# A three-layer cross-attention kernel: score matmuls put next to each other, GpSimd's and the DMA queue's order changed, and another order of the first steps

**Trace summary.** One profiled execution on the slowest core, in us unless ns is written; L12 is line 12 of the kernel. 1 busy time (PEld: TensorE's weight loads), 2 busy tenths in 40 slices (PEclk: granted clock), 3 DMA queues, 4 the chain that ended last, 5 costly groups with the idle time before them and its releaser, 6 DMA issues.

```text
span 414.4 us, 8328 instructions
## 1 busy us (share of the span) xinstructions
PE 381.4 (92%) x2800; PEld 283.9 (69%) x2800; DVE 253.6 (61%) x536; ACT 258.3 (62%) x507; POOL 201.4 (49%) x271
## 2 busy tenths in 40 slices
PE   4679999998999989799999999989999999999991
PEld 3456666675767767466666646868888888888871
DVE  1643457674766675645366668437877777777730
ACT  3534887786767787756776448244666666666630
POOL 5157997986899886720000002740144444444432
PEclk9968999999999999999999999998999999999998
DMA  7644899997899986742299997332133333333222
GB/s 223 175 76 104 187 232 172 216 202 176 180 193 153 223 186 122 177 71 64 84 334 375 386 361 240 130 123 87 28 51 53 51 55 52 53 51 53 26 26 25
DMA packets 99209, 59.85 MB, mean 144 GB/s; under 512 B 70592, under 2 KB 91968, under 8 KB 99168
## 3 DMA queue, kind: packets, MB, share of 16 engines
q1 hardware_dynamic: 94976, 54.01, 53.2%
q0 software_dynamic: 4192, 5.32, 8.3%
HBM read 28.87 MB, written 13.66 MB: 103 GB/s over the span
## 4 chain that ended last, share of the span: by engine, by line
PE 62%; ACT 10%; DVE 9%; DMA 6%; issue 6%; POOL 5%; SPq 1%; POOLq 0%; ACTq 0%; DVEq 0%
PE bank L1117 30%; PE quad L1117 26%; POOL routed_rows L456 4%; DMA pT<-p 3%; ACT prob L546 3%; PE bank L1413 3%; DVE negmax L763 2%; ACT v_hi L470 2%; DVE v_lo L732 1%; PE bank L1434 1%; ACT kT L525 1%; ACT L546 1%; DMA out<-yrow,xrow 1%; DMA cT<-in_ctxT 1%; DVE xrows L795 1%
## 5 line engine op out<-in xcount | busy, mean ns | idle before, releaser
L463 POOL DMA_INDIRECT out<-yrow,xrow x23 | 48.4, 2106 | 85.9 <-ACT yrow L686 80.1
L406 POOL TENSOR_TENSOR p<-prob,p 128x512 f16<-128x512 f32 x64 | 72.0, 1125 | 5.4
L546 ACT ACTIVATE prob<-quad,negmax 128x257 f32<-128x257 f32 x128 | 53.8, 477 | 26.4 <-DVE negmax L763 26.1
L732 DVE TENSOR_TENSOR wl<-wgu,wh 128x1024 fp32r<-128x1024 f32 x46 | 54.4, 1222 | 13.9 <-ACT wh L470 10.7
L470 ACT ACTIVATE wh<-wgu 128x1024 fp32r x46 | 46.1, 1050 | 26.0 <-PE quad L1117 25.8
L403 POOL TENSOR_SCALAR p<-prob 128x512 f16<-128x512 f32 x64 | 39.9, 623 | 34.9 <-ACT prob L546 26.9
L456 POOL DMA_INDIRECT routed_rows<-xrows,sl_i x16 | 15.9, 996 | 80.9 <-DVE xrows L1051 76.3
L732 DVE TENSOR_TENSOR v_lo<-bank,v_hi 128x512 f16<-128x512 f32 x32 | 22.0, 688 | 47.7 <-ACT v_hi L470 47.7
L1117 PE MATMUL quad<-kT,qm 64*128 64x257 f32 x256 | 45.1, 431 | 5.7 <-ACT prob L546 3.5
L1117 PE MATMUL bank<-cT,wk 128*128 128x257 f32 x128 | 43.6, 430 | 6.1 <-DMA cT<-in_ctxT 5.9
L763 DVE TENSOR_REDUCE negmax<-quad 128x2 f32<-128x514 f32 x64 | 43.1, 683 | 4.9 <-PE quad L1117 4.4
(11 more groups left out here) (205 smaller groups left out, 766.2 us busy)
## 6 DMA issues: line engine op xcount, KB each, us to landing
attended<-un SPq DMA_DIRECT2D x32, 132.0 KB, 2.2
wide<-attended SPq DMA_DIRECT2D x8, 528.0 KB, 4.0
cT<-in_ctxT SPq DMA_DIRECT2D x8, 514.0 KB, 4.4
wgu<-in_L_ffn_gate_proj_w SPq DMA_DIRECT2D x8, 512.0 KB, 10.9
wgu<-in_L_ffn_up_proj_w SPq DMA_DIRECT2D x8, 512.0 KB, 10.8
wdn<-in_L_ffn_down_proj_w SPq DMA_DIRECT2D x8, 512.0 KB, 8.2
routed_rows<-pad_row SPq DMA_DIRECT2D x1, 3036.0 KB, 15.7
xrow<-routed_rows SPq DMA_DIRECT2D x23, 132.0 KB, 2.1
```

What stands on the lines that cost most here:

```text
L406: pool.tensor_tensor(out=p16[n % 2][:, h, 1, :, :], in0=prob[n % 4][:, h2, 0:256], in1=p16[n % 2][:, h, 0, :, :], op=ALU.subtract).then_in ...
L463: pool.indirect_dma_start(out, bass.IndirectOffsetOnAxis(ap=xrow[n % NR][:, E:E + 1].bitcast(I32), axis=0), yrow[n % 2][:, :], None, compu ...
L546: act.activation(prob[m % 4][:, g, :], quad[:, g, 0:LK], ACT.Exp, bias=negmax[m % 4][:, g:g + 1]).then_inc(exps, 1)
L732: return dve.tensor_tensor(out=o, in0=i0, in1=i1, op=op)
```

**Timings so far.**

| | us |
|---|---|
| median of the runs (lowest, highest) | 419.52 (417.81, 421.26) |
| the profiled execution | 416.44 |
| its span, first to last instruction | 414.4 |
| TensorE busy in it | 381.4 |
| ScalarE, VectorE, GpSimd busy | 258.3, 253.6, 201.4 |

**Task.**

```python
x = x + _L0_xattn_ref(_layernorm(x), ctx_512, ctx_512, Wq, bq, Wk, bk, Wv, bv, Wo, bo)
x = x + _L0_attn_ref(_layernorm(x), gain, w_q, w_k, w_v, w_o)
x = x + _L0_ffn_ref(_layernorm(x), gate_w, beta, gate_proj_w, up_proj_w, down_proj_w, ...)
# xattn: 16 heads of 16; queries of 32 tokens against 257 context rows of the same sequence
scores = jnp.einsum('bhqd,bhkd->bhqk', qh, kh) * scale
attn = jax.nn.softmax(scores, axis=-1)
out = jnp.einsum('bhqk,bhkd->bhqd', attn, vh)
```

**Patch.** TensorE: the two `s_` of a batch stand next to each other, `u_` follows both, keys are computed five batches ahead instead of four, and the odd jobs are regrouped: `middle(n)` (`w4_`, `lnt_`) behind `u_`, `end(n)` (`cc_`, `wo_`, `vl_`, `q_`) behind the second `k_`. VectorE does both maxima in a row and takes over the copy of `un` from ScalarE in three batches of four (`u_rows`); ScalarE's exponentials are closer together. GpSimd runs all twenty steps of `far_factor` ahead of its first split and scales the next layer's weights one at a time. SyncE issues `attended` one batch later and `context` one batch earlier. In the ramp, x's other seven tiles are loaded ahead of `wv` and `wq`, their statistics come ahead of the first `v_lo_`, the table of exponentials is loaded by an instruction of its own, and `lnt_(1)`, `q_(1)`, `masked_q(1)` move behind the scores of batch 2. x and six weights are handed over in the layout of the tile, so that what goes to a partition is one run in memory.

The core of the diff:

```diff
-W4T = 5
+W4N = (18, 22, 26, 27)
...
-                sp.dma_start(x[:, 0:1, :], x_rows[:, 0:1, :]).then_inc(ld_x0, 16)
+                sp.dma_start(x[:, 0:1, :], a["x"][:, 0:1, :]).then_inc(ld_x0, 16)
...
                 context(0)
-                sp.dma_start(wq[:, :, :], a["L0_xattn_Wq"].rearrange("(k p) n -> p k n", p=P)).then_inc(ld_q, 16)
+                sp.dma_start(x[:, 1:8, :], a["x"][:, 1:8, :]).then_inc(ld_x, 16)
                 sp.dma_start(wv[:, :], a["L0_xattn_Wv"]).then_inc(ld_v, 16)
-                sp.dma_start(x[:, 1:8, :], x_rows[:, 1:8, :]).then_inc(ld_x, 16)
+                sp.dma_start(wq[:, :, :], a["L0_xattn_Wq"]).then_inc(ld_q, 16)
                 context(1)
...
-                    if t >= 1 and j == 0:
+                    if t >= 1 and j == 1:
                         attended(t - 1)
...
-                    if j == 1 and t + 2 < NT:
+                    if j == 0 and t + 2 < NT:
                         sp.wait_ge(V_ps, 4 * t + 4)
                         context(t + 2)
...
+                for i in range(2):
+                    for step in range(10):
+                        far_factor(i, step)
                 for n in range(B):
...
-                    if 17 <= n < 21:
-                        w = n - 17
+                    if 15 <= n < 23:
+                        w, o = divmod(n - 15, 2)
...
-                    if 6 <= n < 26:
-                        far_factor((n - 6) // 10, (n - 6) % 10)
+                        pool.tensor_scalar(out=wraw[:, w, o, :], in0=wraw[:, w, o, :], scalar1=wsc[:, w, o:o + 1], scalar2=1.0,
...
+                first_norm(1, slice(1, NT))
+                table(ACT.Exp, 4)
                 v_hi_(1)
-                first_norm(1, slice(1, NT))
                 exp_(0, 0)
+                exp_(0, 1)
                 k_out(2, 0)
                 k_out(2, 1)
-                exp_(0, 1)
                 v_hi_(2)
                 exp_(1, 0)
-                lnt_out_(1)
+                exp_(1, 1)
                 k_out(3, 0)
                 k_out(3, 1)
-                exp_(1, 1)
                 v_hi_(3)
+                lnt_out_(1)
                 exp_(2, 0)
                 exp_(2, 1)
+                k_out(4, 0)
+                k_out(4, 1)
                 for n in range(B - 3):
                     t, j = divmod(n, 4)
-                    u_out_(n)
                     exp_(n + 3, 0)
-                    if n + 4 < B:
-                        k_out(n + 4, 0)
-                    if t >= 2 and j == 0:
+                    if j == 2:
+                        u_out_(n)
+                    if j == 3 and t + 2 < NT:
+                        lnt_out_(t + 2)
+                    exp_(n + 3, 1)
+                    if t >= 2 and j == 1:
                         cc_out_(t - 2)
-                    if n + 4 < B:
-                        k_out(n + 4, 1)
-                    exp_(n + 3, 1)
+                    if n in W4N:
+                        i = W4N.index(n)
+                        act.wait_ge(w4_ps, i + 1)
...
                         v_hi_(n + 4)
-                    if j == 2 and t + 2 < NT:
-                        lnt_out_(t + 2)
+                    if n + 5 < B:
+                        k_out(n + 5, 1)
...
+                cc_out_(NT - 3)
...
+                def u_rows(n):
+                    dve.wait_ge(U_ps, n + 1)
+                    wait(dve, un_out[n % 4], 16 * (n // 4))
+                    dve.tensor_copy(un[n % 4][:, 0:4 * UW], bank[7][:, 0:4 * UW]).then_inc(u_out, 1)
...
+                dve.wait_ge(ld_x, 16)
+                first_stats(range(1, NT))
+                v_lo_(0)
                 dve.wait_ge(ld_k, 32)
                 dve.wait_ge(mask_ok, 1)
                 masked_q(0)
-                v_lo_(0)
-                dve.wait_ge(ld_x, 16)
-                first_stats(range(1, NT))
                 v_lo_(1)
                 max_(0, 0)
                 max_(0, 1)
                 first_norm(1, slice(1, NT))
                 first_rows(1)
+                max_(1, 0)
                 v_lo_(2)
-                max_(1, 0)
                 max_(1, 1)
-                masked_q(1)
                 v_lo_(3)
                 max_(2, 0)
                 max_(2, 1)
+                masked_q(1)
                 for n in range(B - 3):
                     t, j = divmod(n, 4)
+                    if t >= 2 and j == 2:
+                        x2_(t - 2)
+                    if t >= 1 and j == 3:
+                        last_key(t - 1)
                     max_(n + 3, 0)
-                    if j == 0 and 1 <= t and t + 1 < NT:
-                        v_lo_(n + 3)
-                    if t >= 1 and j == 2:
-                        sums_(t - 1)
-                        last_key(t - 1)
+                    max_(n + 3, 1)
+                    if j != 2:
+                        u_rows(n)
+                    if t >= 1 and j == 0 and t + 1 < NT:
+                        masked_q(t + 1)
                     if t >= 1 and j == 3:
                         cat_(t - 1)
-                    max_(n + 3, 1)
-                    if t >= 2 and j == 1:
-                        x2_(t - 2)
-                    if j == 3 and t + 2 < NT:
-                        masked_q(t + 2)
-                    elif n + 4 < B:
-                        v_lo_(n + 4)
-                    if j == 0 and t + 2 < NT:
-                        first_rows(t + 2)
-                    if n == 0:
+                    if n == 1:
                         dve.wait_ge(BO_ps, 1)
                         dve.wait_ge(ld_b, 16 * N_BIAS)
...
+                    if n + 4 < B:
+                        v_lo_(n + 4)
+                    if j == 1 and t + 2 < NT:
+                        first_rows(t + 2)
...
-                    if t >= 2 and j == 1:
+                    if t >= 2 and j == 2:
                         x2_stats(t - 2)
+                    if t >= 1 and j == 2:
+                        sums_(t - 1)
...
-                    elif m < 4:
+                    elif m < 5:
                         wait(pe, k1_out, m)
                     else:
-                        pe.wait_ge(u_out, m - 3)
+                        pe.wait_ge(u_out, m - 4)
...
-                    pe.wait_ge(k1_out, min(n + 4, B))
+                    pe.wait_ge(k1_out, min(n + 5, B))
...
+                def middle(n):
+
+                    t, j = divmod(n, 4)
+                    if n in W4N:
+                        if j == 2:
...
+                        w4_(W4N.index(n))
+                    elif j == 3 and t + 2 < NT:
...
+                            pe.wait_ge(vl_out, t)
+                        lnt_(t + 2)
+
+                def end(n):
...
-                pe.wait_ge(qm_ok, 2)
-                lnt_(1)
-                q_(1)
                 k_(3, 0)
                 k_(3, 1)
                 v_(3)
+                pe.wait_ge(qm_ok, 2)
+                lnt_(1)
                 s_(2, 0)
                 s_(2, 1)
+                q_(1)
                 pe.wait_ge(v_ones, 2 * NV)
+                k_(4, 0)
+                k_(4, 1)
                 for n in range(B - 3):
                     s_(n + 3, 0)
+                    s_(n + 3, 1)
                     u_(n)
+                    middle(n)
+                    if n + 5 < B:
+                        k_(n + 5, 0)
                     if n + 4 < B:
-                        k_(n + 4, 0)
-                    s_(n + 3, 1)
-                    inner(n)
-                    if n + 4 < B:
-                        k_(n + 4, 1)
                         v_(n + 4)
-                    outer(n)
+                    if n + 5 < B:
+                        k_(n + 5, 1)
+                    end(n)
...
+    given["x"] = given["x"].reshape(NT, P, E).transpose(1, 0, 2)
+    for name in ("L0_xattn_Wq", "L0_xattn_Wo", "L0_attn_w_q", "L0_attn_w_k", "L0_attn_w_v", "L0_attn_w_o"):
+        given[name] = given[name].reshape(2, P, E).transpose(1, 0, 2)
```

More of the change, by code:

```diff
@@ L601, in _ @@
                         act.activation(wsc[:, :, :], wss[:, :, :], ACT.Sqrt).then_inc(w4_dev, 1)
-                    if t in (W4T, W4T + 1) and j < 2:
-                        i = 2 * (t - W4T) + j
-                        act.wait_ge(w4_ps, i + 1)
-                        copy(w4T[:, i % 2, 2 * (i // 2):2 * (i // 2) + 2, :], bank[4][:, :].rearrange("p (w o) -> p w o", w=2)).then_inc(w4_ok, 1)
                     if n == B - 5:
                         n2_out_(0)
+                cc_out_(NT - 3)
                 n2_out_(1)
@@ L1176, in w4_ @@
                     half, k = divmod(i, 2)
-                    pe.wait_ge(w4_n, 8)
+                    pe.wait_ge(w4_n, 4 * (half + 1))
                     for w in range(2):
@@ L1197, in wo_ @@
                     last.then_inc(WO_ps, 1)
-                def inner(n):
+                def middle(n):
+                    t, j = divmod(n, 4)
+                    if n in W4N:
+                        if j == 2:
+                            pe.wait_ge(x2_ok, t - 1)
```

(29 more changed lines are left out.)

20 lines of the change are left out of this document (9 added, 11 removed).

**Outcome.** Change in run time: -1.4%.

The changed kernel takes 412.75 us (median of 4 runs, 410.45 to 413.24) against 418.66 for the kernel before beside it: ratio 0.986, 95% interval 0.982 to 0.991. Run once more, it took 409.02 against 417.56: 0.982 (0.973 to 0.991). So 6 to 8.5 us are saved, where the forecast saw 11.5 on the median's scale.

What follows compares the result with a forecast made beforehand. TensorE was taken to bound the loop, a chain of waits the ramp. Savings of 5.0 us in the ramp and 5.5 in the loop, 10.5 together, gave 405.9 profiled, 408.9 as median, put at 408; range 397 to 417.

Steps and rivals of the forecast that it cites:

- the slower rival: Loop: VectorE's steps wait for whole GpSimd subtractions at the port pair; 5.4 us a batch, 422 (median 425); chance 0.08.
- The ring: Loop: VectorE and ScalarE wait on each other from maximum to next maximum; 18.4 to 19.3 us a group.
- 2 us for these two together: Loop: allowance for two ScalarE table switches and the next stage's first norm rows; 2 us.
- the rival of the ramp without the loop: Ramp gains, loop keeps 5.03 us a batch; about 411 (median 414); chance 0.22 for either half only.
- The DMA queue: nothing: Loop: moving `attended` one batch later and `context` one earlier is off the path and costs nothing.
- the sign that the DMA queue is a bound: Loop: transposes ending waits of TensorE would show the forecast wrong, with the ruled-out DMA queue as bound; no size.
- The ramp, 5.0: Ahead of the loop: the first loop maximum comes earlier, 5.0 us saved, from 2 to 7.
- What follows the loop, let stand at its length: Behind the loop: order kept but for three calls at its head, so no change in length.
- The odd jobs on VectorE: Loop: VectorE's extra work standing between maxima, 2.9 us in a group of four batches.
- The rival of TensorE as the bound: Loop: no closed ring, TensorE stays the bound; 124.5 us of loop, 395 (median 398) in all; chance 0.2.

Runs made afterwards that it cites:

- the two places of the copy: 14 unused 512-column VectorE copies added to the changed kernel, behind `v_lo_` (416.59 us, 0.997 of before) or ahead of it (409.93 us, 0.983).
- the ring cut: Changed kernel with `v_lo_` moved one pass later, between that batch's two maxima: 406.02 us, 0.972 of the kernel before.
- the kernel with both rings shortened: Changed kernel with `v_lo_` between the maxima and `context` fetched in four transfers: 401.93 us, 0.962 of the kernel before.

**Why the prediction was right, and where it was not.**

The direction, the range (397 to 417) and the shape were right; the time, 408, was 4.75 us under the first median and 1 us under the second. Two slips of arithmetic stand in the prediction: 140.8 less 135 is 5.8 and not 5.5, and in the slower rival 22 us a group are 5.5 a batch and not 5.4.

**The ring** was right as a mechanism, and the two places of the copy show that it bounds much of the loop. Its length agreed in part by luck. Measured group by group between maxima in the second profile after, the loop takes 18.45 (batches 8 to 12), 18.79 and 18.55 us without a table switch or the next layer's first norm work, and 20.5 and 20.75 with them: forecast 18.4 to 19.3, and 2 us for these two together, which cost about 4. But the 18.45 was 21.76 in the first profile, the 18.55 is nearly all TensorE's (18.28 busy) and got no shorter with the ring cut, and batches 4 to 8 took only 16.55, which offsets what the dearer groups cost. The loop took 134.55 in that profile (135 forecast) and 138.69 in the first, by which alone the rival of the ramp without the loop would have looked right.

**"The DMA queue: nothing"** failed as a reading, though not as a price of the two moves. I asked only whether `attended` and `context` are on the path by their order. What I didn't ask is what a 514 KB transfer does to the transposes issued next to it, when GpSimd has only two buffers of `p16` to fill meanwhile. In both profiles after TensorE waits for transposes (3.9 us in 3 times; 4.0 in 5), which the prediction named as the sign that the DMA queue is a bound. By the turn shown above this second ring is about as long as the first, 4.89 against 4.71 us a batch. In the first profile after, TensorE's clock also fell behind one such wait, which no term of the sum had.

**The ramp, 5.0** is the term that was mis-sized: 3.7 between the first profiles, 2.8 between the second ones. The maxima of batch 0, in the first profile before and in the first after, split it in two:

```profile
16.99 1.28 DVE L763 TENSOR_REDUCE negmax<-quad 128x2 f32<-128x514 f32 x2
```

```profile
19.03 1.28 DVE L767 TENSOR_REDUCE negmax<-quad 128x2 f32<-128x514 f32 x2
```

From there to the maximum of batch 3 the new order takes 10.07 us instead of 15.82 (10.09 instead of 15.27 in the second profiles): 5.75 and 5.18 saved, so that part of the term was right. What comes ahead of it got 2.0 to 2.4 longer. I gave `wv` and `wq` behind x "a microsecond or two" for `v_(0)` and looked no further. `wq` too came late, up to 5.9 us later than before, and not in every execution; TensorE's pace at that point differed as well. In the two profiles where `wq` was in time the ramp saved 6.1 to 6.5 against the first profile. That longer runs in memory make x shorter didn't show: queued behind the weights it landed 8.4 us after its issue, against 7.8 and 8.3 before. The clock did not fall, as hoped.

**What follows the loop, let stand at its length**, stands as far as two profiles of before can tell: 243.4, and 243.6 to 244.1 us after. But the sum was made against the one profile with 240.70, so nearly 3 us of the 10.5 were lost on paper when the profiled spans were compared.

**The odd jobs on VectorE** that stand in the ring came cheaper than the 2.9 us a group: `first_rows` fell from 882 to 435 ns, `den` from 542 to 480, although GpSimd is busy for 81% of the loop as the sum assumed (`cat_`'s division, under cover, from 1024 to 744). The slower rival, that VectorE's steps wait for whole GpSimd subtractions, happened to one of these eight instructions, a `den` that began 0.20 us behind the start of a subtraction and took 0.99 us, where two of the other three took 0.17:

```profile
102.64 0.99 DVE L736 TENSOR_TENSOR den<-wide 128x16 f32<-128x16 f32 x1
```

```profile
102.44 1.16 POOL L405 TENSOR_TENSOR p<-prob,p 128x512 f16<-128x512 f32 x1
```

By the Trainium skill (SBUF — State Buffer, SBUF: two separate sides) the two engines lock one port pair against each other; 435 ns beside an engine busy for 81% of the time says that its share alone does not price the lock: what matters is whether GpSimd has just begun a subtraction at that moment, as these rows show.

The rival of TensorE as the bound came back as the kernel with both rings shortened: there TensorE is busy for 96% of the loop.

**What to carry to other kernels.**

When a reordering closes a loop between two engines, write it out with its durations, and then look for a second loop of the same length, through buffers and DMA, before counting on what a cut of the first would give: here one cut gave 3 us, the other about 1, both 7. To show that a loop bounds, put the same extra instruction inside and beside it; to see where it bounds, cut it and compare stretch by stretch. And take two profiles of each kernel before a difference of 1% is put down to a stage.

**What the hardware showed that was not expected.**

In the shared expert VectorE stands for up to 11 us while TensorE's records go on at their usual pace: in the second profile after the last matmul that feeds `hid` is recorded at 258.25 with 0.40 us, and `hid` starts at 268.04:

```profile
258.25 0.40 PE L1127 MATMUL quad<-sguh,xnl 128*128 128x512 f32 x1
262.96 0.80 PE L1127 MATMUL bank<-sdn,hT 128*128 128x256 f32 x1 [4.31 <-ACT hT L469]
```

It comes in both kernels and in all profiles but one. The semaphore for which `hid` waits is recorded at 267.96, 9.3 us behind the recorded end of that matmul. What holds TensorE's results back there stays open; only ScalarE's instruction stream was ruled out.
